# Waits per tile ahead of the gathers, an earlier GELU table, a last tile in halves, and dummy products left out

## What was changed

Each of the 25 tiles gets a count of its own: TensorE turns the plan of slots, VectorE takes each tile's highest slot and turns it into a semaphore value, and GpSimd waits for that value before the gather of the tile. Six gathers instead of four stand ahead of the first normalisation, and the later ones are issued a step earlier, from tile 6 on. A one-column GELU stands at the end of ScalarE's second stage. The scaling of gb2_bc moves from the start of the last stage to its step 4. The last tile goes from the first to the second product in two halves of 512 columns. The 8 dummy products in each of steps 0, 1 and 2 are left out, and 14 dummies in step 31 become 4. The change in constants and in the places of counts in `used` is not shown.

```diff
         STEPS3 = NT + 12
+
+        def halves_of(t):
+            return [slice(0, HID // 2), slice(HID // 2, HID)] if t == NT - 1 else [slice(0, HID)]
 
...
 
-            for r, s in enumerate(y_stored):
-                ge_alone(pool, s, pool.value_load(used[0:1, r:r + 1], min_val=16 * 12, max_val=16 * SLOTS // 2))
+            pool.wait_ge(plan_seq, SEQ_B + 6)
+
+            def rows_stored_for(t):
+                pairs = pool.value_load(used[0:1, t:t + 1], min_val=16, max_val=16 * SLOTS // 2)
+                for s in y_stored:
+                    ge_alone(pool, s, pairs)
 
...
 
-            for t in range(4):
+            for t in range(6):
+                rows_stored_for(t)
                 gather(t)
             for t in range(2):
                 norm_scale(t)
                 norm_shift(t)
-            gather(4)
+            rows_stored_for(NT)
             for step in range(STEPS3):
...
                     norm_scale(t)
-                if (t := tile_at(step, 0)) is not None and t >= 5:
+                if (t := tile_at(step, -1)) is not None and t >= 6:
                     gather(t)
...
                 if isinstance(g, int) and 2 * g + j == 6:
+                    pe.wait_ge(place_ready, NT // U)
+                    nc.tensor.transpose(PS[0:NT, 3, 64:64 + P], slot_f[:, 0:NT], ident)
                     invert_plan(3, 0, NT, CB)
+                if isinstance(g, int) and 2 * g + j == 7:
+                    pe.wait_ge(plan_seq, SEQ_B + 2)
+                    nc.tensor.transpose(PS[0:1, 3, 200:200 + NT], slot_f[0:NT, 0:1], ident[0:NT, 0:NT]).then_inc(inv_done, 1)
                 if now and not (isinstance(now[0], int) and now[0] == 0):
...
                     else:
-                        e = pe.value_load(expert_of[0:1, bass.ds(s, 1)], min_val=0, max_val=E - 1)
                         with pe.If(expert < E):
+                            e = pe.value_load(expert_of[0:1, bass.ds(s, 1)], min_val=0, max_val=E - 1)
                             y_products(s, e)
...
             for step in range(STEPS3):
-                if step in (NT + 5, NT + 6):
+                if step == NT + 5:
                     keep_busy(14, 1)
+                if step == NT + 6:
+                    keep_busy(4, 1)
                 if (t := tile_at(step, 7)) is not None:
                     pe.wait_ge(hqT_ready, t + 1)
                     ge(pe, out_ready, t)
                     for c in range(HC):
+                        if t == NT - 1 and c == HC // 2:
+                            pe.wait_ge(hqT_ready, t + 2)
                         last = mm(PS[:, 7, 0:D], hqT[:, c, :], w2q[:, c, :], start=(c == 0), stop=(c == HC - 1))
...
                     ge(pe, hqT_ready, t)
-                    turn_codes(6, hq, HC).then_inc(th_done, 1)
+                    if t == NT - 1:
+                        turn_codes(6, hq[:, 0:HID // 2], HC // 2).then_inc(th_done, 1)
+                        pe.wait_ge(hq_ready, t + 2)
+                        pe.wait_ge(x3_ready, NT)
+                        turn_codes(3, hq[:, HID // 2:HID], HC // 2).then_inc(th_done, 1)
+                    else:
+                        turn_codes(6, hq, HC).then_inc(th_done, 1)
                 if step == NT + 3:
...
                                       start=(k == 0), stop=(k == KC - 1))
-                    last.then_inc(f1_done, 1)
+                        if half == 1 or t == NT - 1:
+                            last.then_inc(f1_done, 1)
                 batches(step, 3)
                 if (t := tile_at(step, 0)) is not None:
                     pe.wait_ge(xn3_ready, t + 1)
                     ge(pe, xqT_ready, min(t - 3, NT))
                     transposes(0, xn3, P, KC).then_inc(t31_done, 1)
-                if step < 3:
-                    keep_busy(8)
 
...
             steps(act, step2, 2, SLOTS, ends=1, head=2)
+            nc.scalar.activation(ebias[:, 0:1], nhalf[:, :], ACT.Gelu)
 
...
                     ge(act, f2_done, t)
-                    nc.scalar.activation(flat(hqT[:, :, :]), bank_h(6, HC * P),
-                                         ACT.Identity, bias=code_zero[:, :]).then_inc(hqT_ready, 1)
+                    if t == NT - 1:
+                        for half, bk in enumerate((6, 3)):
+                            act.wait_ge(th_done, t + 1 + half)
+                            cols = slice(half * HC // 2, (half + 1) * HC // 2)
+                            nc.scalar.activation(flat(hqT[:, cols, :]), bank_h(bk, HC // 2 * P),
+                                                 ACT.Identity, bias=code_zero[:, :]).then_inc(hqT_ready, 1)
+                    else:
+                        nc.scalar.activation(flat(hqT[:, :, :]), bank_h(6, HC * P),
+                                             ACT.Identity, bias=code_zero[:, :]).then_inc(hqT_ready, 1)
                 batches(step, 2)
                 if (t := tile_at(step, 5)) is not None:
                     act.wait_ge(h2s_done, t + 1)
                     ge(act, th_done, t)
-                    nc.scalar.activation(hq[:, :], hg[:, t % 2, :], ACT.Identity, bias=code_bias[:, :],
-                                         scale=amh[:, t, 2:3]).then_inc(hq_ready, 1)
+                    for cols in halves_of(t):
+                        nc.scalar.activation(hq[:, cols], hg[:, t % 2, cols], ACT.Identity, bias=code_bias[:, :],
+                                             scale=amh[:, t, 2:3]).then_inc(hq_ready, 1)
                 batches(step, 3)
...
                     ge(act, hq_ready, t - 1)
-                    nc.scalar.activation(hg[:, t % 2, :], hb[:, :], ACT.Gelu).then_inc(gelu_done, 1)
+                    for n, cols in enumerate(halves_of(t)):
+                        act.wait_ge(hb_ready, t + 1 + n)
+                        nc.scalar.activation(hg[:, t % 2, cols], hb[:, cols], ACT.Gelu).then_inc(gelu_done, 1)
 
...
+                    ins = v.tensor_scalar(used[0:1, NT + 1:NT + 1 + E], bcum[0:1, :], float(CA), None, ALU.add)
+                if piece <= 31:
+                    place_tiles(piece - 32 + TA // U).then_inc(place_ready, 1)
             def tokens_b():
+
+            def last_slots():
+                v.tensor_reduce(slot_f[0:NT, 0:1], PS[0:NT, 3, 64:64 + P], AX, ALU.max).then_inc(plan_seq, 1)
+
+            def gather_waits():
+                row = used_f[0:1, 0:NT]
+                dve.wait_ge(inv_done, 3)
+                v.tensor_scalar(row, PS[0:1, 3, 200:200 + NT], 0.5, -0.25, ALU.mult, ALU.add).then_inc(plan_seq, 1)
+                dve.wait_ge(plan_seq, SEQ_B + 3)
+                v.tensor_scalar(row, row, MAGIC, MAGIC, ALU.add, ALU.subtract).then_inc(plan_seq, 1)
+                dve.wait_ge(plan_seq, SEQ_B + 4)
+                v.tensor_reduce(used_f[0:1, NT:NT + 1], row, AX, ALU.max).then_inc(plan_seq, 1)
+                dve.wait_ge(plan_seq, SEQ_B + 5)
+                v.tensor_scalar(used[0:1, 0:NT + 1], used_f[0:1, :], 16.0, 16.0, ALU.mult, ALU.add).then_inc(plan_seq, 1)
...
                     tokens_b()
+                    last_slots()
+                if isinstance(g, int) and 2 * g + j == 8:
+                    gather_waits()
                 if before:
...
 
-            dve.wait_ge(bc_in, 16 * 3)
-            v.tensor_scalar(gb2_bc, gb2_bc, tg[:, 3:4], None, ALU.mult).then_inc(gb2_seq, 1)
-
             for step in range(STEPS3):
+                if step == 4:
+                    dve.wait_ge(bc_in, 16 * 3)
+                    v.tensor_scalar(gb2_bc, gb2_bc, tg[:, 3:4], None, ALU.mult).then_inc(gb2_seq, 1)
                 if (t := tile_at(step, 9)) is not None:
...
                     dve.wait_ge(gelu_done, t + 1)
-                    v.tensor_reduce(amh[:, t, 0:1], hg[:, t % 2, :], AX, ALU.max, apply_absolute_value=True).then_inc(amh_done, 1)
+                    for n, cols in enumerate(halves_of(t)):
+                        dve.wait_ge(gelu_done, t + 1 + n)
+                        v.tensor_reduce(amh[:, t, 2 * n:2 * n + 1], hg[:, t % 2, cols], AX, ALU.max, apply_absolute_value=True).then_inc(amh_done, 1)
+                    if t == NT - 1:
+                        dve.wait_ge(amh_done, t + 2)
+                        v.tensor_tensor(amh[:, t, 0:1], amh[:, t, 0:1], amh[:, t, 2:3], ALU.max).then_inc(amh_done, 1)
                 if (t := tile_at(step, 5)) is not None:
                     dve.wait_ge(tB_done, t + 1)
                     v.scalar_tensor_tensor(X[:, t, 0:D], PS[:, 3, 0:D], tg[:, 1:2], X[:, t, 0:D], ALU.mult, ALU.add).then_inc(x3_ready, 1)
                 if (t := tile_at(step, 7)) is not None:
-                    dve.wait_ge(amh_done, t + 1)
+                    dve.wait_ge(amh_done, t + 3 if t == NT - 1 else t + 1)
                     v.tensor_scalar(amh[:, t, 1:2], amh[:, t, 0:1], EPS, 1.0 / 127, ALU.max, ALU.mult).then_inc(h1s_done, 1)
...
                     ge(dve, gelu_done, t)
-                    v.scalar_tensor_tensor(hb[:, :], flat(PS[:, 4:6, :]), inv1[:, t:t + 1],
```

(21 more changed lines are left out.)

## What the kernel has to compute

```python
x = x + tanh(g_xattn[0]) * L0_xattn(layernorm(x), ctx, ctx)       # softmax attention, 361 keys
x = x + tanh(g_ffn[0])   * L0_ffn(layernorm(x))                   # 8 experts, top 2
x = x + tanh(g_xattn[1]) * L1_xattn(layernorm(x), ctx, ctx)       # (q k^T) v, no softmax
x = x + tanh(g_ffn[1])   * L1_ffn(x)
...
def L0_ffn(x):                          # w: weight of a token for an expert, 0 outside its top 2
    out = 0
    for i in range(8):
        y = relu((x * w[:, i]) @ w1[i].T + b1[i]) @ w2[i].T + b2[i]
        out = where(w[:, i] > 0, y, out)
...
def L1_ffn(x):                          # 256 -> 1024 -> 256, activations rounded to 8-bit codes per row
    h = layernorm(x, gamma, beta)
    h = gelu(qlinear(h, w1, b1))
    return qlinear(h, w2, b2)           # rows scaled by 127 / max|row|, rounded; weights -1, 0, 1
```

## Where the time went without the edit

| what | value |
|---|---|
| median of three runs | 590.54 us |
| the profiled execution | 584.24 us, its span 582.5 us |
| TensorE matmul busy, mean granted clock | 550.3 us (94%), 0.982 |
| VectorE, ScalarE, GpSimd busy | 350.8, 303.9, 196.8 us |
| last stage, 450 to 500 us: PE, VectorE, ScalarE busy of 50 us | 48.73, 46.30, 45.93 us |
| around the stage change, 380 to 395 us: PE busy of 15 us | 8.45 us |
| last 13 us: PE busy | 8.39 us |
| mean of a whole-tile operation in the last stage: bias add L1634, GELU L1123, maximum L1604, rounding L1109, copy of the codes L1103 | 1282, 1066, 1210, 1243, 1104 ns |
| mean of one gather L579 on GpSimd | 1656 ns |

### Its profile

One profiled execution on the slowest core, in us unless ns is written; L12 is line 12 of the kernel. 1 busy time (PEld: TensorE's weight loads), 2 busy tenths in 40 slices (PEclk: granted clock), 3 DMA queues, 4 the chain that ended last, 5 costly groups with the idle time before them and its releaser, 6 DMA issues.

```text
span 582.5 us, 13297 instructions
## 1 busy us (share of the span) xinstructions
PE 550.3 (94%) x4186; PEld 487.6 (84%) x4187; DVE 350.8 (60%) x1082; ACT 303.9 (52%) x801; POOL 196.8 (34%) x381
## 2 busy tenths in 40 slices
PE   8989999999999999999999999966889999999987
PEld 6868888887888889999999999956778888887855
DVE  3665655567766753333333333343489999998984
ACT  2334554554422333333333333344499999988975
POOL 3112211111342111111111111128577777776340
PEclk8999999999999999999999999986999999999989
DMA  8996699886228918222131212143766767761001
GB/s 309 422 371 220 240 278 353 273 268 209 95 70 319 367 44 330 59 90 89 49 128 36 89 36 89 38 175 64 225 166 164 224 172 206 209 189 40 29 20 37
DMA packets 33010, 98.89 MB, mean 170 GB/s; under 512 B 3849, under 2 KB 20144, under 8 KB 30016
## 3 DMA queue, kind: packets, MB, share of 16 engines
q1 hardware_dynamic: 22896, 86.41, 43.1%
q0 software_dynamic: 5264, 7.53, 6.8%
q10 hardware_dynamic: 4800, 4.31, 2.2%
HBM read 85.21 MB, written 13.02 MB: 169 GB/s over the span
## 4 chain that ended last, share of the span: by engine, by line
PE 78%; DVE 7%; DMA 6%; ACT 4%; issue 3%; POOL 1%; DVEq 1%; ACTq 0%; POOLq 0%; SPq 0%
PE PS L822 16%; PE PS L814 16%; PE PS L720 6%; PE PS L889 6%; PE PS L700 6%; PE PS L879 6%; PE PS L937 3%; PE PS L731 3%; PE PS L691 3%; PE PS L905 2%; DMA out<-W2A 2%; PE PS L869 2%; PE PS L670 2%; PE PS L733 1%; PE PS L709 1%
## 5 line engine op out<-in xcount | busy, mean ns | idle before, releaser
L1049 ACT ACTIVATE WK<-PS,WK 128x128 f32<-128x128 f32 x256 | 72.4, 370 | 145.6 <-PE PS L814 103.5
L814 PEld LDWEIGHTS PS<-WK 128*128 128x128 f32 x928 | 107.2, 192 | 3.1 <-issue 2.2
L814 PE MATMUL PS<-WK 128*128 128x128 f32 x928 | 109.0, 276 | 0.2 <-DVE WK L1476 0.2
L822 PE MATMUL PS<-W2A,WK 128*128 x464 | 105.5, 380 | 2.3 <-issue 1.4
L822 PEld LDWEIGHTS PS<-W2A,WK 128*128 128x128 f32 x464 | 85.9, 190 | 14.2 <-issue 3.7
L951 ACT ACTIVATE WK<-PS 128x200 f32<-128x200 f32 (+2 forms) x162 | 50.7, 340 | 81.7 <-PE PS L709 37.9
L1476 DVE COPY WK<-W1A 128x512 f32 x128 | 49.5, 430 | 36.9 <-PE PS L814 33.1
L1531 DVE SCALAR_TENSOR_TENSOR WK<-PS,tg,b_bc 128x256 f32<-128x256 f32 x32 | 15.5, 484 | 76.0 <-PE PS L822 71.2
L889 PE MATMUL PS<-W2A,W1A 128*128 128x100 f32 (+1 forms) x384 | 49.0, 278 | 0.7 <-ACT W2A L951 0.7
L889 PEld LDWEIGHTS PS<-W2A,W1A 128*128 128x128 f32 (+1 forms) x384 | 46.6, 194 | 2.9 <-ACT W2A L951 1.2
L539 POOL COPY idx_c<-tok_u 128x1 uint32 (+1 forms) x24 | 4.4, 181 | 127.3 <-DVE WK L1483 118.9
(11 more groups left out here) (263 smaller groups left out, 1045.7 us busy)
## 6 DMA issues: line engine op xcount, KB each, us to landing
W1A<-in_ctx_pack SPq DMA_DIRECT2D x44, 745.0 KB, 4.6
W2A<-in_ctx_pack SPq DMA_DIRECT2D x20, 745.0 KB, 5.8
W1A<-in_w1m SPq DMA_DIRECT2D x8, 1024.0 KB, 9.5
W2A<-in_w2m SPq DMA_DIRECT2D x8, 1024.0 KB, 10.5
slot_outputs<-WK ACTq DMA_DIRECT2D x32, 128.0 KB
out<-W2A SPq DMA_DIRECT2D x25, 128.0 KB
token_rows<-X SPq DMA_DIRECT2D x2, 1290.0 KB, 9.8
token_rows<-X SPq DMA_DIRECT2D x3, 645.0 KB, 8.3
```

The costliest lines, as they stand in the source:

```text
L814: last = mm(PS[:, half, c * P:(c + 1) * P], w1s[k][:, cols], xsT[:, k, :], start=(k == 0), stop=(k == KC - 1))
L822: last = mm(PS[:, 4, 0:D], hT[:, c, :], W2[:, e, c, :], start=(c == 0), stop=(c == HC - 1))
L1049: last = nc.scalar.activation(hT[:, n, :], PS[:, half, c * P:(c + 1) * P], ACT.Relu, bias=b1s[:, r, n:n + 1])
```

## Expected

TensorE was taken as about full between the last stage's two ends, so only these could give time: 0 + 3.5 - 1 + 2.5 = 5 us, called 6 with slack; from 590.5 it predicted 583.5 us, range 575 to 588.

## Measured

New time over old: 1.019, so slower.

The changed kernel took 599.79, 598.73, 599.65 and 593.26 us, median 599.19, against 590.6 us before (four runs, 584.0 to 591.09). The ratio to before is 1.019 with a 95% interval of 1.0144 to 1.0236 (the two medians alone would give 1.015); in a second set of executions, again beside before, it was 1.0133 (1.0023 to 1.0243). So the change costs 1.3 to 1.9%, some 8 to 11 us.

What follows compares the result with a forecast made beforehand.

Steps and rivals of the forecast that it cites:

- some slack: Start of the last stage's pipeline: an allowance raising the summed gain from 5 to 6 us.
- the hand-over: From expert stage to last stage: first normalised tile between 2 us earlier and 2 us later, taken as zero.
- the run-in: Pipeline start of the last stage: 3.5 us gained from filled idle time, less 1 us for the low clock.
- can start near 384: Stage change on GpSimd: six early gathers can start near 384 us, where the first gather before started at 391.42.
- The cadence feared: GpSimd's six early gathers: each loads its count and compares twice, 2.5 to 3.2 us apart, sixth ending between 398 and 402.
- I take back 1 us: Start of the last stage's pipeline: fewer dummy products may keep the clock low longer, costing 1 us.
- the way to the slower side: Register loads delay tile 0 by over 3 us, missing dummies hold half clock 10 us more: 592 us.
- The table load: Last stage's start on ScalarE: the 1.28 us load moves into idle time, part of a 3.5 us gain.
- The halves: Last tile at the kernel's end: halves overlap about half of four serial steps, less extra operations, gaining 2.5 us.
- The term of 3.5 us for the run-in: Last stage's start: fifth and sixth gathers off GpSimd's path, table load moved, three dummy groups gone; 3.5 us gained.

## Review

### Why the prediction was wrong

Forecast were 583.5 us, 7 below before, range 575 to 588. Its own terms add up to 5 us of gain, called 6 with some slack; 590.5 less 6 is 584.5, so the forecast took off 1 us more than they give. Measured were 599.19 us, 8.6 above before, and 596.0 against 586.75 the second time.

The main cause is the new gather part: a wait per tile, six gathers ahead of the first normalisation and the later ones a step earlier. In the profiles it moves the first normalised tile of the last stage from 13.2 to 19.7 us behind the output of the last used slot. In two kernels that differ by it alone, both with the earlier table, the halves and all dummies, the ratio to before was 0.9935 (0.9895 to 0.9976) without it and 1.0063 (1.0026 to 1.01) with it, 1.3% or 7.5 us. The second cause is that the dummy products of the first three steps are gone. With the gathers as before that took the ratio from 0.9935 to 1.0015 (0.9972 to 1.0058), 0.8% or 4.7 us, hardly clear of noise; with the new gathers from 1.0063 to 1.0133 and 1.019, 4 to 7.5 us. The rest of the change (table, halves) gave back 0.65%, 3.9 us. Together that is 1.4%, against a measured 1.3 and 1.9%.

The two profiles, of 599.79 and 584.24 us, show where the time goes behind that output: 6.5 us in the hand-over, where zero was forecast; 6.8 us in the run-in from tile 0 to tile 5, where a gain of 2.5 was forecast; 0.8 us gained in the middle and 1.3 from tile 24 on, where 2.5 was forecast.

**The step that failed first: early gathers "can start near 384", so the hand-over is zero.** It took for granted that a tile's own last slot lies far ahead of the stage's last. It does not. Worked out from the reference's inputs by the kernel's own planning rule, the last used slot, number 28, holds the 64 rows of one rare expert, and they come from 22 of the 25 tiles, tile 0 among them with 8 rows. So tile 0 has to wait for the end of the stage, and on GpSimd, which works in order, every other tile's gather stands behind tile 0's. In the changed kernel tile 0's gather started 6.83 us behind the output of that slot; before, with two waits for all used slots, 3.88.

The 2.95 us between them come from the count. Each store adds 16 to the semaphore of its buffer. The count is one number for both, 16 times one more than half the tile's last slot (rounded down). Slots are numbered from 0 and stored in turn into two buffers; for slot 28 the count asks 15 stores of each buffer, and the fifteenth of the second is that of slot 29, an empty one. The exact waits of before ask 15 stores of one and 14 of the other. The traces fit: in the changed kernel the gather was released by a store of slot outputs and started at 398.71, 2.55 us behind the issue of the empty slot's store (396.16), while before it started at 391.42, ahead of that store (391.83). No kernel with a wait per tile that leaves the empty store out was run.

**The prediction costed the six gathers, but set their cost against a start that did not come.** All six stand ahead of the first normalisation on GpSimd: from the first gather to the first normalised tile took 12.88 us instead of 9.35. With four gathers ahead, and the waits per tile and everything else of the change kept, the first normalised tile came 4.1 us sooner (15.6 instead of 19.7 us behind the last used slot's output), and the kernel took 590.76 us, a ratio of 1.0037 (0.9994 to 1.0081). So with the dummies left out most of what the gather part costs is in these two gathers, and little in the late start: with the gathers wholly as before the ratio was 1.0015. The cadence feared, 2.5 to 3.2 us for the added register loads and compares, was not there: six gathers started within 10.08 us, 2.0 apart on average, against 2.2 for the first four before.

**"I take back 1 us" for the clock was mis-sized.** The mechanism was named, and the way to the slower side (592 us) even had the clock at half for 10 us more and tile 0 over 3 us late. But it was held unlikely, and it put the delay down to register loads, which added nothing visible here. In the changed kernel the granted clock stayed at half for 25 us behind the first real product, in a second profile 16 us; with the three groups of dummies put back, 4 us. Tile 0 to tile 5 then took 23.6 us instead of 31.65 and 28.4, and all ten executions lay between 587.9 and 591.95 us, where the changed kernel's eight lie between 591.52 and 603.44. Taking the same dummies from the kernel before gave 24 us at half clock in the profiled execution, and split ten executions into five at 586 to 591 us and five at 598 to 600. The dummies' own time, about 0.6 us a group at full clock, is small beside that.

The Trainium skill, "TensorE: Matmul & The Clock Gate", section "What's actually happening", says that the number of slow products at the start of one and the same kernel differs from execution to execution. This case's traces agree: the first eight float32 products took 1.99 us in the profile of before and 3.78 us in that of the same kernel without the three groups of dummies, which is the same program up to the last stage. In the middle of a kernel it was so too: 25 and 16 us at half clock in two profiles of the changed kernel.

**The table load was right.** It ran at 401.55, behind ScalarE's last slot and ahead of 8.54 us of idle time, 1.28 us long, and the run-in from tile 0 to tile 5 in the kernel with table and halves alone was 1.4 us shorter than before. The Trainium skill, "ScalarE: Activation LUTs", section "What ACT_TABLE_LOAD costs", gives about 1283 ns for the load itself, and the trace agrees with 1.28 us.

**The halves were over-sized.** Forecast were 2.5 us; from the end of the last first-layer product to the last output took 7.10 us instead of 8.29, so 1.2 us. Two halves cost more than the whole: 1.41 us against 1.28 for the bias add, 1.52 against 1.24 for the rounding, 1.27 against 1.11 for the copy of the codes; and the steps overlap only in part.

**The term of 3.5 us for the run-in was over-sized too.** Only the table load's 1.4 us showed; taking the fifth and sixth gathers off GpSimd's path there gave nothing: with the dummies in, tile 0 to tile 5 took 23.6 us with six gathers ahead and 23.4 with four.

**What stays open.** How much the longer idle time at the stage change adds to the clock's late return isn't settled. In the changed kernel the 32 dummies ahead of the last stage run as 14 and 18 with a gap between them, did not bring the clock back, and end 6.8 us ahead of the first real product; with the gathers as before and the later dummies out they run as one block, in which the clock came back, but it fell again within 1 us of the first real product. Without the later dummies the return then took 25 us behind that product in both kernels with the gathers as before, and 25, 16 and 9 us in forms with the new ones. Nor is it shown why the kernel before without dummies reached 598 to 600 us in five of ten executions, and the one with the earlier table and the halves stayed at or below 593.22 in all ten: table and halves are worth 3.9 us. In the first one's profile the clock fell once more at 437.0, for 3.2 us, behind the late table load. Of the 3.9 us, the profiles show 1.4 in the run-in, 1.2 at the end, and 1.0 between tile 5 and tile 24 that nothing here explains.

### What to carry to other kernels

A wait per tile only helps if the tile's own condition comes true earlier: look up which producer the first consumer really needs. Compute exact counts for each semaphore, since one rounded count for two can wait for a store that carries nothing. On an engine that works in order, issue only as many transfers ahead of the first dependent step as that step needs. Before filler products are dropped as cheap savings, time the kernel over many executions with and without them: they may decide when the clock comes back, and one profile doesn't show how often.

### What the runs showed of the hardware

A busy TensorE isn't a fast one. In the changed kernel it was busy 4.86 of every 5 us from 415 to 430 us with float32 products, and the granted clock stayed at 0.50 throughout. With 24 small bf16 dummy products put among the same float32 ones, each group followed at once by real work, the clock was back about 4 us behind the first real product; twelve products of the second attention then took 1.43 us instead of 2.62. Over all eight profiles the clock was back 4, 5 and 5 us behind the first real product with the dummies, and 9, 16, 25, 25 and 25 us without.

The same idle time doesn't always cost the clock. TensorE waited 1.83 us for the late GELU table in the kernel before and in the same kernel without the three groups of dummies. In the first the granted clock stayed at 1.00; in the second, where it had been back at full for 6.8 us, it fell to 0.50 right behind the wait, for 3.2 us.

Waits on register values on GpSimd cost nothing visible between gathers: 1.84 to 2.29 us from one to the next with them, 2.06 to 2.27 without.
